# Two joins of a blockwise triangular inverse sent out product by product in turn, on different rows of TensorE's array

### What does this kernel compute?

```python
def step(S, inp):
    q_t, k_t, v_t, a_t, b_t = inp
    kS = jnp.einsum('bhk,bhkv->bhv', k_t, S)
    bk = (b_t[..., None] * k_t)[..., :, None]
    S = a_t[..., None, None] * (S - bk * kS[..., None, :]) + bk * v_t[..., None, :]
    o = jnp.einsum('bhk,bhkv->bhv', q_t, S)
    return (S, o)
...
x = x + 0.5 * _L0_ffn_ref(_layernorm(x), ...)
x = x + _L0_attn_ref(_layernorm(x), ...)
x = x + 0.5 * _L0_ffn_ref(_layernorm(x), ...)
```

### Which lines change?

The third join of the second chunk's heads, `join(a, 2, 1)`, and the fourth join of the first chunk's heads, `join(a, 3, 0)`, become one function, `join_pair(a)`. It waits for what both wait for and sends out their products alternately: one of the third join (rows 0 to 63 of the array, partitions 64 to 127 of bank 2), then one of the fourth (rows 64 to 127, partitions 0 to 63 of bank 0). In TensorE's list it stands where `join(a, 3, 0)` stood, so the third join of the second chunk's heads comes behind steps that it stood ahead of. The lists of the other engines are unchanged.

```diff
+            def join_pair(a):
+
+                half = UH * a
+                pe.wait_ge(b_TB, 2 * a + 2)
+                pe.wait_ge(j_dve, 5 * a + 4)
+                pe.wait_ge(j_act, 4 * a + 2)
+                pe.wait_ge(b_R, NBLK * (a + 1))
+                for v in range(H):
+                    col = slice(64 * v, 64 * v + 64)
+                    second = pe.matmul(bank[2][HIGH, col], R[LOW, half + H + v, HIGH], TB[LOW, H + v, :], start=True, stop=True)
+                    if v == H - 1:
+                        second.then_inc(j_full, 1)
+                    last = pe.matmul(bank[0][LOW, col], TB[HIGH, v, :], R[HIGH, half + v, HIGH], start=True, stop=True)
+                last.then_inc(j_full, 1)
+
...
-            join(0, 2, 1), step("KQ", 1, 0), step("KK", 3, 1), join(0, 3, 0), join(0, 3, 1), step("Q", 2, 0)
+            step("KQ", 1, 0), step("KK", 3, 1), join_pair(0), join(0, 3, 1), step("Q", 2, 0)
...
-            join(1, 1, 0), join(1, 1, 1), kept_busy(2), step("KQ", 3, 0), kept_busy(2), join(1, 2, 0), join(1, 2, 1)
-            step("KQ", 3, 1), join(1, 3, 0), m_T(0), join(1, 3, 1), m_way_up(0, 0, 1, 2), m_way_up(0, 3)
+            join(1, 1, 0), join(1, 1, 1), kept_busy(2), step("KQ", 3, 0), kept_busy(2), join(1, 2, 0), 
+            step("KQ", 3, 1), join_pair(1), m_T(0), join(1, 3, 1), m_way_up(0, 0, 1, 2), m_way_up(0, 3)
```

### What does the profiler show before the change?

How to read it: one execution, slowest core, us unless ns; L and a number is a source line. 1 busy time by engine, 2 the same in 40 slices (tenths; PEclk the granted TensorE clock), 3 DMA queues, 4 the chain that set the end, 5 groups by cost and what they waited for, 6 DMA issues and landing times.

```text
span 209.1 us, 5339 instructions; the slowest of 8 cores (208.1 to 209.1 us)
## 1 busy us (share of the span) xinstructions
PE 201.4 (96%) x2148; PEld 175.4 (84%) x2148; DVE 104.8 (50%) x320; ACT 128.1 (61%) x256; POOL 69.3 (33%) x123
## 2 busy tenths in 40 slices
PE   7999999899999999999999999999999999997994
PEld 7988876677884576899889988698999999997994
DVE  1434048640559497259759683372446454134320
ACT  2165559999967978787566453584531664715641
POOL 4301844700038500029487200446930144012200
PEclk9999999999999999999999999999999999999999
DMA  4997600000000000000000000000000000000000
GB/s 88 303 298 245 202 0 2 0 5 0 0 3 2 0 3 5 3 3 0 3 2 0 3 0 3 6 3 0 3 0 2 3 0 3 0 0 0 3 25 25
DMA packets 3527, 6.51 MB, mean 31 GB/s; under 512 B 560, under 2 KB 2352, under 8 KB 3248
## 3 DMA queue, kind: packets, MB, share of 16 engines
q1 hardware_dynamic: 3088, 6.04, 9.7%
q10 hardware_dynamic: 416, 0.14, 0.4%
HBM read 5.92 MB, written 0.26 MB: 30 GB/s over the span
## 4 chain that ended last, share of the span: by engine, by line
PE 92%; ACT 4%; issue 1%; DVE 1%; POOL 0%; DVEq 0%; POOLq 0%
PE bank L1143 10%; PE bank L1168 7%; PE bank L1092 7%; PE bank L1018 6%; PE bank L1019 6%; PE bank L1090 5%; PE bank L1166 3%; PE bank L1041 3%; PE bank L1284 3%; PE bank L1293 3%; PE bank L1251 3%; PE bank L1327 3%; PE bank L1196 3%; PE bank L1332 3%; PE bank L1098 3%; PE bank L1274 3%
## 5 line engine op out<-in xcount | busy, mean ns | idle before, releaser
L792 ACT ACT_TABLE_LOAD x20 | 25.7, 1283 | 2.1 <-issue 1.8
L1143 PE MATMUL bank<-wqkv,nT 128*128 128x512 f32 x48 | 23.7, 608 | 0.8 <-ACT KT L921 0.7
L380 POOL TENSOR_TENSOR V<-V,vs 128x1024 f32<-128x1024 f32 x4 | 7.6, 1898 | 36.8 <-ACT vs L865 21.3
L1018 PE MATMUL bank<-l_hi,h_hi 128*128 128x256 f32 x64 | 16.7, 284 | 0.6 <-DVE l_hi L496 0.6
L1019 PE MATMUL bank<-l_hi,h_lo 128*128 128x256 f32 x64 | 16.4, 280 | 0.0
L403 POOL TENSOR_TENSOR P<-A,T 128x15 f32<-128x15 f32 (+7 forms) x30 | 8.1, 269 | 24.5 <-DVE A L664 22.1
L1143 PEld LDWEIGHTS bank<-wqkv,nT 128*128 128x128 f32 x48 | 8.0, 190 | 7.6 <-issue 3.6
L415 POOL TENSOR_TENSOR h_lo<-h,h_hi 128x512 fp32r<-128x512 f32 x8 | 10.0, 1273 | 12.5 <-ACT h_hi L962 11.6
L1092 PE MATMUL bank<-V,h 128*128 128x256 f32 x64 | 14.0, 379 | 0.0
L1092 PEld LDWEIGHTS bank<-V,h 128*128 128x128 f32 x64 | 12.2, 190 | 1.7
L1090 PE MATMUL bank<-l_lo,h_hi 128*128 128x256 f32 x64 | 12.9, 282 | 0.0
(11 more groups left out here) (218 smaller groups left out, 543.7 us busy)
## 6 DMA issues: line engine op xcount, KB each, us to landing
h<-in_h SPq DMA_DIRECT2D x2, 1024.0 KB, 9.9
wqkv<-in_wqkv SPq DMA_DIRECT2D x3, 512.0 KB, 12.7
w<-in_w SPq DMA_DIRECT2D x3, 256.0 KB, 5.9
wo<-in_wo SPq DMA_DIRECT2D x1, 512.0 KB, 16.5
wm<-in_wm SPq DMA_DIRECT2D x2, 256.0 KB, 15.6
out_x<-xin SPq DMA_DIRECT2D x2, 128.0 KB, 1.9
xin<-in_x SPq DMA_DIRECT2D x1, 128.0 KB, 3.2
xin<-in_x ACTq DMA_DIRECT2D x1, 128.0 KB, 3.5
```

Of the source, the lines that this page charges most:

```text
L380: pool.tensor_tensor(V[:, u, :], V[:, u, :], vs[:, u].unsqueeze(2).to_broadcast([128, H, 128]), ALU.mult).then_inc(v_scaled, 1)
L792: act.add_instruction(mybir.InstLoadActFuncSet(name=nc.get_next_instruction_name(), act_func_set_id=tables[f]))
L1018: pe.matmul(out, w_hi, x_hi, start=start, stop=False)
L1143: pe.matmul(out[:, :], nT[:, C * c:C * c + C], wqkv[:, x, 512 * g:512 * g + 512], start=True, stop=True).then_inc(FULL[kind], 1)
```

### How fast was the old version?

| | us |
|---|---|
| median of 3 runs | 214.09 (211.21 to 219.53) |
| the profiled execution's time | 211.06 |
| its span, slowest of 8 cores | 209.1 (208.1 to 209.1) |

### What was expected?

TensorE was taken to set the pace where the change acts. 211.06 plus 1.9 lost at the first place minus 0.7 gained at the second gave 212.3; with the median before at 214.09, the forecast was 213.6 us, range 211.2 to 217.0.

### Faster or slower?

The kernel now needs 0.8% more time.

| | before | after |
|---|---|---|
| median, us | 211.52 (21 runs) | 212.94 (21 runs) |
| ratio to before | | 1.008, 95% interval 1.007 to 1.0089 |
| span of the profiled execution, us | 209.1 | 211.1 |
| PE busy, us | 201.4 (96%) | 199.9 (95%) |
| granted clock of TensorE, over the cores | 0.999 to 1.0 | 0.998 to 1.0 |

The change makes the kernel slower by 0.8%.

The account below looks back on a forecast made before the run.

Parts of the forecast that it names:

- the pair go out in about 1.15 us in place of 2.1: Both places, TensorE: 32 records on different rows overlap, about 1.15 us instead of about 2.1, close to 1 us removed each.
- the pair at the first place can't start before VectorE's eviction: First place: the pair needs VectorE's eviction of bank 1, ending 98.56; it starts at 98.6, the old fourth join at 98.76.
- the last join then waits for ScalarE's eviction of bank 2: First place: pair ends near 99.75, ScalarE evicts bank 2 (0.59) to 100.4, last join runs to 101.5, 0.7 later.
- the diagonal copies then hold up the last eviction and the solve: First place, ScalarE in order: two copy sets of 1.74 each delay the last eviction; solve at 104.55 instead of 102.61, 1.9 lost.
- the gain at the second place: Second place: VectorE's eviction is done by 141.25, nothing long stands behind on ScalarE; 0.7 us gained.
- the 0.95 us of its sum: Second place: of 0.95 us, the short wait for ScalarE, partly covered by two transposes, takes about 0.25.
- 211.06 + 1.9 - 0.7 = 212.3: Whole kernel, an execution like the profiled one: 211.06 us, plus 1.9 lost at first place, minus 0.7 gained at second.
- 213.6: Whole kernel: time forecast in us, range 211.2 to 217.0, put there because the measured median before lay higher, at 214.09.
- The way to no loss: First place: the 1.9 us run into slack later in the chunk chain; only the second place's gain is left, 210.4 beside 211.06.
- The way to more loss: Both places: a pair without any overlap loses another 1 us at each, 214.3 on the same footing as 211.06.

### Why the forecast failed, though its mechanism held

The change acts at two places: in the inverse of the first two chunks (the first place, near 98 us) and in that of the last two (the second place, near 144 us). At each, the third join of the second chunk's heads and the fourth join of the first chunk's heads go out as one pair, the last join follows, and then `solve` reads the result.

What made the kernel slower: at the first place, where the pair takes the place of the fourth join, the third join of the second chunk's heads now comes later, and ScalarE, which runs its list in order, must evict it before it makes eight diagonal copies (3.48 us) and the last eviction, for which the solve waits. In the kernel after, that last eviction starts at 104.11 in place of 101.42 us and TensorE stands idle for 1.02 us ahead of the solve. From the start of the second join to the solve it is 12.97 us in place of 10.95, so 2.02 are lost. With nothing changed but four of the copies put ahead of the eviction in ScalarE's list, the stretch fell to 11.79 us and the kernel from a ratio of 1.008 to 1.0007 (0.9991 to 1.0023). So 1.18 of the 2.02 us are ScalarE's order. Moving VectorE's normalisation of 2.32 us out of the way as well took back 0.74 more (11.79 to 11.05): VectorE evicts the bank for which the pair waits, 6.21 us after the second join in both kernels, and TensorE, which no longer has the third join of the second chunk's heads to send out meanwhile, got there early and waited 0.30 and 0.21 us. With both moved, a wait of 0.77 us behind the pair was left, and the first place broke even within 0.1 us.

Point by point:

- The forecast had the pair go out in about 1.15 us in place of 2.1. Right: 32 records of 64x64 on alternating row groups took about 1.1 us (143.81 to 144.89 at the second place). With the same products in two runs, one behind the other, they took 1.83 to 1.88.
- It said that the pair at the first place can't start before VectorE's eviction, and so hardly sooner than the old fourth join. Right: 98.84 against 98.76. It was forecast at 98.6.
- It said that the last join then waits for ScalarE's eviction of bank 2. Right: it waited 0.74 us. The run that moved the products without alternating them took the same 1.88 us from the first of them to the last join, with no wait in it, so at this place alternating bought nothing.
- It said that the diagonal copies then hold up the last eviction and the solve, and that this costs 1.9 us. Right in path and size: the loss was 2.02 us. But the copies are not all of it: with four of them out of the way 0.84 us of the loss stayed, as VectorE's eviction and the wait behind the pair lay hidden beside them.
- It put the gain at the second place at 0.7 us. The size was off: 0.50. The joins saved the 0.95 us of its sum (0.96 by the starts of the records), but the wait for ScalarE cost 0.46 where 0.25 stood in the sum. The eviction started at 144.99, 1.18 us after the pair's first product, and ended at 145.58, and the last join started another 0.14 us later, at 145.72. The sum names no such way back from ScalarE to TensorE. With the pair at this place alone the kernel took 0.9969 of the time before (0.9952 to 0.9986).
- It added up 211.06 + 1.9 - 0.7 = 212.3. That sum of +1.2 us has the right sign and most of the size: the two places measured +2.02 and -0.50, +1.52 together, and the timing says 1.7.
- It then took 213.6, as the median before lay at 214.09. This is the step that failed. The sum was worked out on an execution of 211.06 us, and its 1.2 us were then not added to the number that they were to be compared with; a number between the two bases was taken instead. 213.6 beside 214.09 says 0.5 us faster, against the forecast's own sum, and the kernel became slower. The sum as a ratio, 212.3 / 211.06 = 1.006, stands beside the measured 1.008. The 214.09 was a median of three runs that lay between 211.21 and 219.53; 21 runs of the same kernel have 211.52. That 213.6 lies only 0.7 us from the measured 212.94 is luck: a base 2.6 us too high covered a difference of the wrong sign.

The way to no loss that was named, slack later in the chain of chunks, did not come: the stretch from the solve to the second place stayed near 36.8 us (36.77 before, 36.85 after, on cores that spread by 0.4 us and more), with TensorE at work through nearly all of it, so what was lost at the first place arrived at the second.

The way to more loss, a pair without any overlap, was priced at another 1 us at each place. The run without alternation measured it: nothing at the first place (12.96 us against 12.97) and 0.32 us at the second (5.43 against 5.11). At the first place TensorE's longer work fell into time in which it would have waited for the eviction, which the price left out.

The Trainium skill, "TensorEngine Tiling (Array Packing)", section "PSUM Bottleneck", says that tiling speeds up TensorE but not the evacuation of PSUM. The trace agrees: the evictions stayed at 0.59 us on ScalarE and 0.69 on VectorE, and after the pair it was one of them that the last join waited for.

### What carries over to other kernels?

When products are moved later in TensorE's list so as to pack them, follow their eviction: find it in the list of the engine that makes it and read what stands behind it there, because an in-order engine passes the delay on to work that had nothing to do with the change. Ask too what stands between the packed products and the next product that reads their result. Here packing was worth 0.32 us where two transposes stood between, and nothing where nothing did: the next product waited for the eviction anyway, and the time saved turned into idle time. And work out a forecast as a difference or a ratio on one execution, and apply it whole to whatever number stands for before.

### What did the runs show that was not expected?

- The two joins of eight products sent out on one row group and then on the other took 1.83 and 1.88 us for 32 records, where 32 records on one row group took from 139.38 to the next step at 141.39, 2.01 us.
- VectorE's `n0_rows(0)`, two normalisations of 128x128, took 2.32 us in its old place and 1.40 us when it stood behind VectorE's last eviction of the joins, 5.3 us later as counted from the second join. The first line is from the run with only four of ScalarE's copies moved, the second from the run in which the normalisation was moved as well:

```profile
94.36 2.32 DVE L469 TENSOR_SCALAR xa<-xin,lnn_mv,lnn_rs 128x128 f32<-128x128 f32 x2
```

```profile
101.15 1.40 DVE L469 TENSOR_SCALAR xa<-xin,lnn_mv,lnn_rs 128x128 f32<-128x128 f32 x2
```

In each pair of normalisations one is long: 1.94 us from 94.75 to 96.69 in the old place, 1.15 us from 101.15 to 102.30 in the new one. Each of these ends 0.1 us behind the end of an instruction of GpSimd, which ran from 94.70 to 96.60 in the first of these runs and from 100.32 to 102.22 in the second. Two normalisations of the same size at 138.94 us in the kernel before, with GpSimd idle, took 0.33 us each. That VectorE waited for GpSimd there is what these times suggest; no run took GpSimd's work away, so it is not shown.
